# Places within a range of nodes kept, broadcast and compared as single bytes

## The edit

The place of an edge becomes an unsigned byte in place of a bfloat16 number. The table in HBM has half the bytes (a row of 1876 bytes, one of them unused), the broadcast moves half the bytes, the subtraction that makes the places writes bytes, and the comparison reads bytes and writes bfloat16 as before. The tensors for the DMAs are still named in two-byte elements, half as many.

```diff
+U8 = mybir.dt.uint8
+LW = (GE + 1) // 2
...
-    loc_table = nc.dram_tensor("loc_table", (G, GE), BF16, kind="Internal").ap()
+    loc_table = nc.dram_tensor("loc_table", (G, LW), BF16, kind="Internal").ap()
...
-        nat_loc16 = later(G, [GE // 2 + 1], "p f -> p f").bitcast(BF16)
+        nat_loc8 = later(G, [GE // 4 + 1], "p f -> p f")
...
-        locB = lent[0:WR, stream_at:stream_at + GE + 1].bitcast(BF16)[:, 0:2 * GE].rearrange("p (b e) -> p b e", b=2)
+        loc_bytes = lent[0:WR, stream_at:stream_at + LW]
+        locB = loc_bytes.bitcast(BF16).rearrange("p (b e) -> p b e", b=2)
+        loc8 = loc_bytes.bitcast(U8).rearrange("p (b e) -> p b e", b=2)
...
-            sp.dma_start(loc_table, nat_loc16[:, 0:GE]).then_inc(f_tab, 16)
+            sp.dma_start(loc_table, nat_loc8[:, :].bitcast(BF16)[:, 0:LW]).then_inc(f_tab, 16)
...
-                    ve.tensor_scalar(MT[:, px, :, :].rearrange("p j e -> p (j e)"), locB[:, px, :], iota_n[:, :], None,
+                    ve.tensor_scalar(MT[:, px, :, :].rearrange("p j e -> p (j e)"), loc8[:, px, 0:GE], iota_n[:, :], None,
                                      ALU.is_equal).then_inc(f_MT, 1)
...
-            did(ve.tensor_tensor(nat_loc16[:, 0:GE].rearrange("g (b e) -> g b e", b=BN),
+            did(ve.tensor_tensor(nat_loc8[:, :].bitcast(U8)[:, 0:GE].rearrange("g (b e) -> g b e", b=BN),
                                  pieces, firsts.broadcast_to([G, BN, BT * T]), ALU.subtract))
```

## The computation

```python
h = (x @ W.T).reshape(n, H, D)
h_src, h_dst = h[src], h[dst]
alpha = jnp.einsum('ehd,hd->eh', h_src, a_src) + jnp.einsum('ehd,hd->eh', h_dst, a_dst)
enc = jax.nn.relu(edge_attr @ edge_W.T + edge_b).reshape(-1, H, D)
alpha = alpha + jnp.sum(enc * h_dst, axis=-1)
alpha = jnp.where(alpha >= 0, alpha, 0.2 * alpha)
amax = jax.ops.segment_max(alpha, dst, num_segments=n)
ex = jnp.exp(alpha - amax[dst])
denom = jax.ops.segment_sum(ex, dst, num_segments=n)
attn = ex / jnp.maximum(denom[dst], 1e-10)
out = jax.ops.segment_sum(h_src * attn[..., None], dst, num_segments=n)
```

## Baseline

| what | before |
|---|---|
| time, median of 3 | 3549.61 us |
| profiled execution, its own time | 3547.82 us |
| its span | 3546.1 us |
| TensorE busy | 2683.4 us (76%) |
| VectorE busy | 2633.9 us (74%) |
| GpSimd busy | 2199.3 us (62%) |
| ScalarE busy | 1718.3 us (48%) |
| mean DMA rate | 113 GB/s |
| granted TensorE clock, mean | 0.798 |

### Profiler output for the unedited kernel

One profiled execution on the slowest core, in us unless ns is written; L12 is line 12 of the kernel. 1 busy time (PEld: TensorE's weight loads), 2 busy tenths in 40 slices (PEclk: granted clock), 3 DMA queues, 4 the chain that ended last, 5 costly groups with the idle time before them and its releaser, 6 DMA issues.

```text
span 3546.1 us, 60792 instructions
## 1 busy us (share of the span) xinstructions
PE 2683.4 (76%) x10478; PEld 1757.0 (50%) x10478; DVE 2633.9 (74%) x5850; ACT 1718.3 (48%) x4377; POOL 2199.3 (62%) x1786
## 2 busy tenths in 40 slices
PE   3775477777777777777777777777777777279998
PEld 2564244444444444444444444444444444178887
DVE  6846588888888888888888888888888888634445
ACT  1322455555555555555555555555555555034443
POOL 1101588888888888888888888888888887300000
PEclk9967577777787787778778777877877787659999
DMA  5351555555555555555555555555555554300000
GB/s 128 117 149 39 131 133 132 131 130 131 134 127 132 132 130 131 131 133 127 132 132 130 132 130 134 128 131 133 128 132 131 133 128 109 80 24 18 17 17 20
DMA packets 388394, 400.74 MB, mean 113 GB/s; under 512 B 189978, under 2 KB 321637, under 8 KB 387929
## 3 DMA queue, kind: packets, MB, share of 16 engines
q0 software_dynamic: 211200, 226.32, 26.1%
q1 hardware_dynamic: 177169, 174.16, 18.6%
HBM read 348.04 MB, written 50.44 MB: 112 GB/s over the span
## 4 chain that ended last, share of the span: by engine, by line
PE 46%; DVE 28%; issue 14%; ACT 7%; DVEq 2%; DMA 1%; POOL 1%; SPq 1%; ACTq 0%; POOLq 0%
PE bank L1017 19%; DVE shared L1630 6%; PE encP L978 5%; ACT early L1194 5%; DVE early L1557 5%; DVE early L1551 4%; PE hdP L1106 2%; PE bank L1106 2%; PE encP L1095 2%; PE bank L1020 2%; PE hdP L982 2%; PE hdP L1095 2%; PE bank L1009 2%; DVE early L1615 1%; DVE crow L1638 1%
## 5 line engine op out<-in xcount | busy, mean ns | idle before, releaser
L777 POOL DMA_INDIRECT shared<-node_table,src_g x1650 | 2124.3, 1287 | 533.9 <-issue 527.6
L1017 PE MATMUL bank<-shared 125*128 125x264 f32 x3300 | 1052.3, 466 | 116.4 <-DVE shared L1630 116.4
L1551 DVE TENSOR_TENSOR early<-early,hdP 125x528 f32<-125x528 f32 x880 | 586.1, 666 | 432.3 <-ACT early L1194 431.7
L1017 PEld LDWEIGHTS bank<-shared 125*128 125x128 f32 x3300 | 716.4, 233 | 330.0 <-DVE shared L1630 202.1
L1194 ACT ACTIVATE early<-encP 125x528 f32<-125x528 f32 x880 | 507.4, 577 | 721.8 <-PE encP L978 720.2
L1557 DVE TENSOR_REDUCE early<-early 125x16 f32<-125x528 f32 x880 | 581.4, 661 | 0.0
L978 PE MATMUL encP<-WencP,xnT 21*125 21x264 bf16 x1650 | 452.6, 357 | 126.4 <-ACT early L1194 73.6
L1201 ACT ACTIVATE shared<-iota_w,xnT 125x128 f32<-125x128 f32 x1650 | 534.6, 389 | 0.0
L1630 DVE TENSOR_TENSOR shared<-shared 125x768 f32<-125x768 f32 x550 | 521.2, 948 | 0.5 <-ACT shared L1230 0.5
L982 PE MATMUL hdP<-xnT,MT_mem 126*125 126x264 bf16 x1650 | 463.1, 366 | 0.0
L978 PEld LDWEIGHTS encP<-WencP,xnT 21*125 21x125 bf16 x1650 | 198.4, 159 | 372.7 <-issue 202.9
(11 more groups left out here) (297 smaller groups left out, 3020.3 us busy)
## 6 DMA issues: line engine op xcount, KB each, us to landing
xnT<-loc_table SPq DMA_DIRECT2D x110, 461.4 KB
xnT<-window_table SPq DMA_DIRECT2D x550, 65.0 KB
shared<-node_table,src_g POOLq DMA_INDIRECT x1650
state_table<-early SPq DMA_DIRECT2D x110, 132.0 KB, 5.2
window_table<-early SPq DMA_DIRECT2D x50, 173.2 KB
early<-break_table SPq DMA_DIRECT2D x110, 62.5 KB
state_table<-MT_mem SPq DMA_DIRECT2D x1, 6188.0 KB
node_table<-early SPq DMA_DIRECT2D x50, 119.0 KB
```

The lines of the kernel that those rows point to most:

```text
L777: po.indirect_dma_start(out=Gr[:, par, j, :], out_offset=None, in_=node_table, in_offset=bass.IndirectOffsetOnAxis(ap=src_g[:, par, j:j + ...
L1017: mm = pe.matmul(sums[:, 0:HD], M[:, py, j, :], Gr[:, py, j, 0:HD], start=(j == 0), stop=False)
L1551: ve.tensor_tensor(pr[:, u % 2, 0:count, :], er[:, u % 2, 0:count, :], hdP[0:T, 2 * (u % 2):2 * (u % 2) + count, 0:HD], ALU.mult).then_inc ...
```

## Timing with the edit

Slower: a run takes 3.1% more time than it did.

The kernel takes 3662.86 us (median of 4 runs, 3646.32 to 3667.94) against 3549.82 us before (median of 4): a ratio of 1.0312, with a 95% interval of 1.0295 to 1.0328. It is 113 us slower, where no change was forecast.

What follows compares the result with a forecast made beforehand. The prediction took the loop, about 2620 of 3546 us, to be bound by waits round TensorE, ScalarE and VectorE. It summed 3549.6 + 0 (loop) - 2 (first comparison's wait) to about 3547.5 us, range 3540 to 3562.

Steps and rivals of the forecast that it cites:

- the rate on bytes: VectorE's comparison: a byte operand loses the fastest rate, 0.49 us longer, 110 times, 54 us more VectorE busy time.
- room on VectorE and TensorE: After the comparison: 1.18 us free before TensorE and 1.90 us VectorE idle absorb 0.49 us, so the loop keeps its period.
- a comparison of 2.114 us: Strongest way to a slower kernel: 1.41 us more, 0.23 us a group reaching the chain, 25 us in all, about 3575 us.
- the broadcast is off the path: Halving the broadcast frees DMA time nothing in the loop waits for; only the first comparison's 5.9 us wait shrinks, some 2 us.
- GpSimd left out of the sum: In the group loop, the chain of waits goes round TensorE, ScalarE and VectorE and hardly touches GpSimd; loop change 0.
- A longer hold of the gathers: Possible smaller loss if the comparison holds up GpSimd's gathers longer, since they run almost without a gap; no size given.

## Review

### Why the prediction was wrong

The forecast was no change, 3547.5 us (3540 to 3562); the kernel took 3662.86 us against 3549.82 us.

**Main cause.** The comparison on bytes keeps VectorE busy 1.19 us in place of 0.70 us, and a gather of GpSimd that is issued under it is held for that time: 0.84 us in place of 0.36 us. GpSimd had about 0.48 us a group to spare, and that used all of it. The gathers slid back under further VectorE instructions, and their time grew from 2124.3 to 2244.2 us with the gaps between them as before. These 119.9 us are nearly the 118 us by which the loop grew. In about every third group VectorE waited some 2.0 us for a gather and the step took 27.5 in place of 23.9 us. The proof is the pair of kernels with 14 gathers a group in place of 15: 3550.13 us without the change and 3550.14 us with it. Given 1.51 us a group of room on GpSimd, the 113 us are gone.

**Right: the rate on bytes.** The forecast was that a byte operand drops to the rate of four-byte numbers, 1.197 us for this size. It took 1.193 us. The Trainium skill (VectorE: DVE Perf Modes, What auto-detection actually checks) gives the fastest mode to an operation that has only 16-bit tensors of step ±1 and also a single source, with source and destination in SBUF and their outermost dimensions both even or equal; where the tensors are not all 16-bit it is the slower two-port mode. The trace agrees, 0.705 us against 1.193 us.

**Right for this change: room on VectorE and TensorE.** The forecast was that 0.49 us fits into the 1.18 us before TensorE takes up the messages and the 1.90 us that VectorE then stands idle. With a gather left out of each group, none of it reached the time. Three times as much was too much: with the comparison in a form of 2.16 us that holds no gather, the kernel took 3659.5 us, 111 us more than the kernel before, at a granted clock of 0.73 against 0.78 in the loop. The prediction had priced a comparison of 2.114 us at 25 us in all, from the time beyond the 1.18 us alone; that price was too low.

**Right: the broadcast is off the path.** Places kept and moved as two bytes, with only the comparison on bytes, gave 3667.4 us, so the whole loss is there without the shorter rows, and moving 26 MB less bought nothing clear of the runs' spread. The first comparison's wait for its row fell from 5.9 to 4.3 us, close to the 2 us forecast.

**Wrong: GpSimd left out of the sum.** The step that failed was that the chain of waits hardly touches GpSimd and the loop so keeps its period. A longer hold of the gathers was named as a possible smaller loss and given no price; it cost 113 us. The rows to price it were in the trace before: 15 gathers of 1.21 us with gaps of 0.30 us are 22.7 us, with the holds 23.8 us, in a step of 23.89 us. An engine with so full a step has room only in what it can shed. Part of the holds was such room: the messages (the product of gathered rows and weights on VectorE) held gathers that came early. Added up over the loop of the kernel before, the messages' holds are 80 us with 15 gathers a group and 28 us with 14, a difference of 0.48 us a group. The waits of GpSimd in the two kernels with 14 gathers give the same room, 0.48 us, just about the 0.49 us that the comparison grew by.

**Why the loss is larger than what was taken.** A shortfall near zero a group would cost little by itself. But the comparison and the messages after it lie in one order on VectorE and shifted together, so the hold by those messages did not shrink; and gathers that came later fell under two more pieces of messages. Added up by the instruction under which a gather was issued, the messages' holds grew from 80 to 173 us, and the comparisons' from 37 to 61 us. In a step of the kernel after, five gathers took 2.05, 1.79, 1.78, 1.75 and 1.29 us, 2.6 us of holds, and 14 gathers fitted in 23.86 us where 15 were needed. Each gather lost is 1.5 us of delay; after two or three groups the buffers were used up and VectorE waited, 2.17 us in the step looked at. TensorE was idle 3.5 us by then, and its next six message matmuls took 2.78 in place of 1.55 us, at a granted clock of 0.72 in place of 1.00 in the 6 us around them. There were 34 steps of 27.46 us, 121 us over the old step, against 118 us by which the loop grew. That it is the messages' holds that keep the gathers from catching up is read from the trace; no run moved the messages to test it.

### What to carry to other kernels

An engine without visible waits and with only its own fixed gaps can be nearly full: price any change of what can hold it up, even when nobody waits for it yet and the chain of waits leaves it out. To estimate how much room such an engine has, leave out one unit of its work and read the wait that appears, less that unit and the usual gap. When an operand's type changes on VectorE, look at how long its instructions hold GpSimd's, and not only at VectorE's own time.

### What the runs showed of the hardware

- A gather by indirect DMA from GpSimd takes 1.21 us alone. One that is issued under a VectorE comparison with one source in SBUF, or under an operation with two sources in SBUF, ends 1.08 to 1.09 us after that instruction's end. Where the comparison followed such messages at once, the gather ended 1.45 us after the messages and 0.35 us after the comparison. The Trainium skill (SBUF — State Buffer, Who interferes with whom) has a VectorE instruction in a two-port mode contend with GpSimd for a shared pair of ports, and one with two inputs in SBUF contend with a GpSimd instruction that reads SBUF; the trace agrees, with holds of up to 0.93 us (the longest gather took 2.142 us).
- The hold goes the other way too. In the late steps of the kernel after, a VectorE operation on 1x8 numbers that takes 0.22 us took 0.49 us when it began 0.72 us into a gather, and ended 0.03 us before that gather. The Trainium skill (SBUF — State Buffer, Who interferes with whom) says of the two-port modes that whichever is issued first has the pair for the whole instruction and the other blocks. The trace agrees for the later part of a gather and differs for its start: the same operation took its usual 0.22 us when it began up to 0.40 us into one. The measurement decides for these instructions. The comparisons were not lengthened (700 to 711 ns before, 1189 to 1197 ns after), but nearly all of them began before the gather that they held or while the messages were already holding it.
- The form of the comparison with an accumulator took 2.16 us and held no gather: one issued 0.60 us after the start of such a comparison took its usual 1.21 us.
